# Post-norm attention and channel-mix layer on one core: value products in four runs a batch, zeroing in two portions, small stages at new steps

## The chip, the cores and the metric

The kernel runs on one core of one Trainium2 chip (trn2). The metric is the device time of one execution in microseconds (us); lower is better. TensorE is written PE in the profile, VectorE DVE, ScalarE ACT, GpSimd POOL, and SyncE SP; SP only issues DMAs here.

## The reference

One transformer layer on x of shape 8 x 512 x 128 in float32, with 16 heads of 8 elements.

```python
qkv = x @ w_attn + b_attn                      # 8 sequences, T = 512, C = 128
q, k, v = split(qkv)                           # 16 heads of 8
att = softmax(causal(q @ k.T / sqrt(8)))       # per head, 512 x 512
x = layernorm(x + (att @ v) @ w_proj + b_proj)
xr = mu_r * x + (1 - mu_r) * x_prev            # x_prev: the row before, in time
xk = mu_k * x + (1 - mu_k) * x_prev
out = sigmoid(xr @ W_r.T) * (square(relu(xk @ W_k.T)) @ W_v.T)
x = layernorm(x + out)
```

## The kernel before

The kernel takes the 8 sequences in turn. The attention of one is cut into `GROUPS = 4` groups of heads, two groups make a batch, and a group has `UNITS = 10` units. So a sequence has `STEPS = 40` steps, one unit each, and all engines run through the same 320 steps in program order. There is no scheduler: tables of numbers (`PE_AT`, `ACT_AT`, `DVE_AT`, `POOL_AT`) say at which step of a sequence an engine does a small stage, and semaphores join the engines.

At every step PE does the logits of one unit (`logits`, into `ex_ps`, two PSUM banks) and, `LEAD = 20` steps ahead, the products from which the row maxima come (`maxima`, into `mx_ps`, three banks). ACT takes the exponential of each unit (`exps`), so PE can be two units ahead of it. DVE reduces each unit of maxima (`reduce_maxima`), so PE can be three units ahead of it. The maxima of a group are split in two bf16 parts on POOL (`parts`), transposed on DVE (`maxima_turned`) and written by four DMAs into spare rows of the stacked queries `q_st` (`stack_maxima`), so that the later logits come out with the maximum subtracted.

When a group's ten exponentials are done, POOL zeroes what lies behind the causal diagonal (`group_zeroed`: six instructions, three for each half of the partitions, and a wait after each three). The semaphore `causal` counts them, and `squares_zeroed` says how many of them a value product needs. The value products of a batch (`weighted_values`, into `pv_ps`) are eight runs, i = 0 to 7, of eight matmuls, 32 output rows each; the widths of the runs are 512, 448, 64, 384, 128, 320, 192 and 256 columns. Table `PV_AT` puts them at steps 1, 3, 4, 5, 7, 8, 9 and 10 after the end of their batch. The sums go through ACT (`sums`), a transpose on PE (`Y0`, `Y1`) and a division on DVE (`normalise`).

The rest of a sequence is a chain of small stages, which runs in the steps of the next sequence: `ynT`, `proj`, a layer norm (`add1`, `stats1`, `aggregates1`, `deviations1`, `norm1`), `x1T`, `kT`, `r`, `squares`, `kv`, `gated`, `add2`, and a second layer norm (`stats2`, `aggregates2`, `deviations2`, `norm2`). The small PE stages share two PSUM banks (`sh_ps`). In the other direction, the queries and keys of the next sequence are made during the current one: `xT`, `q`, `k` on PE, then each is split in three bf16 parts, high on ACT (`highs`), mid on ACT (`mids`) after a subtraction on DVE (`rests`), low on POOL (`lows`). Each part goes by DMA into bands of `q_st` and `k_st` (`stack`), and at step 20 the first maxima product of the next sequence waits for all of them:

```python
if g == 0 and u == 0:
    wait(pe, q_stacked, b * Q_DMAS + Q_DMAS)
    wait(pe, k_stacked, b * K_DMAS + K_DMAS)
```

SP issues its DMAs in one fixed order. In sequence b that is: the turned maxima of group 1, the high parts of q and k, the mid parts, the turned maxima of group 2, the low part of q, the low part of k, the store of sequence b-2, the turned maxima of group 3, two loads, the turned maxima of the next group 0.

Of the kernel before, what the change touches and what calls it, by code (L numbers as in the profile page):

```python
# [11 lines left out]
P = 128  # L12
# [18 lines left out]
SIDES = 2  # L31
# [16 lines left out]
TURN_AT = 1  # L48
# [6 lines left out]
ACT_AT = {"xT": 2, "q": 4, "k": 6, "q_mid": 7, "k_mid": 8, "sums1": 11, "ynT": 15, "v": 20, "x1T": 25, "kT": 28,  # L55
          "r": 30, "sums0": 31}
DVE_AT = {"aggregates2": 0, "q": 5, "k": 7, "Y1": 13, "add1": 17, "stats1": 18, "stats1b": 19, "aggregates1": 20,
          "norm1": 22, "norm1b": 23, "Y0": 33, "gated": 35, "stats2": 38, "stats2b": 39}
POOL_AT = {"deviations2": 1, "residual": 2, "norm2": 3, "q_low": 8, "k_low": 9, "deviations1": 21, "squares": 29,
           "add2": 36}  # L60

SHARED_ORDER = sorted(PE_AT, key=PE_AT.get)
SHARED_BANK = {name: i % 2 for i, name in enumerate(SHARED_ORDER)} | {"wT": 0, "bp": 1}
HEAD_ORDER = "xT q k v wT bp".split()
TAIL_ORDER = ["Y1"]


def shared_uses():

    n, at = [0, 0], {}  # L70

    def use(b, name):
        n[SHARED_BANK[name]] += 1
        at[b, name] = n[SHARED_BANK[name]]

    for name in HEAD_ORDER:
        use(-1, name)
    for b in range(NB):
        for name in SHARED_ORDER:
            prev_missing = b == 0 and name in ("Y1", "ynT", "proj", "x1T", "kT", "r", "kv")  # L80
            next_missing = b == NB - 1 and name in ("xT", "q", "k", "v")
            if not (prev_missing or next_missing):
                use(b, name)
    for name in TAIL_ORDER:
        use(NB, name)
    return at


SHARED_USES = shared_uses()


# [5 lines left out]
def block_kernel(nc, x, w_attn, b_attn, w_proj, b_proj, W_r, W_k, W_v, mu_r, mu_k, out):  # L97
    with ExitStack() as ctx:
# [258 lines left out]
        def _(pe):  # L357
# [13 lines left out]
            def x_transposed(step_b, b):  # L371
                wait(pe, xin_loaded[b % 2], (b // 2 + 1) * 16)
                transpose4("xT", step_b, lambda t: x_in[b % 2][:, t, :])

            def queries(step_b):
                wait_read(pe, "xT", step_b)
                ps, full = bank("q", step_b)
                mm(ps[:, :], w_q[:, :], xT[:, :], start=True, stop=True).then_inc(full, 1)  # L378

            def keys(step_b):  # L380
                ps, full = bank("k", step_b)
                mm(ps[:, :], w_k[:, :], xT[:, :], start=True, stop=True).then_inc(full, 1)  # L382

            def values(step_b):

                w_v = w_in[:, 2 * C:3 * C].rearrange("p (n e d) -> p n e d", e=2, d=HD)
                ps, full = bank("v", step_b)
# [41 lines left out]
            def weighted_values(b, h, i, groups=(0, 1)):  # L429
# [667 lines left out]
```

## Time and profile before

| what | us |
|---|---|
| median of 2 runs | 431.66 (430.25 to 433.07) |
| the profiled execution | 426.53 |
| its span, first to last instruction | 424.8 |
| PE busy, DVE busy, ACT busy, POOL busy | 331.7, 272.7, 221.7, 203.9 |
| mean granted clock of PE, as a share of 2.4 GHz | 0.90 |

The busy times are shares of one span and say what each engine has to do; they don't say when. The profiled execution lies 5.1 us under the median of the two timed runs.

### The profile page before, as it was taken

The numbers are of one execution on the slowest core, as the hardware profiler recorded it, in microseconds if no ns is written. First come the engines' busy times: TensorE is split into PE (matmuls) and PEld (weight loads), VectorE is DVE, ScalarE is ACT, GpSimd is POOL, SyncE is SP. The second block draws the span as 40 slices with busy tenths as digits, with TensorE's granted clock in tenths as the row PEclk, the third lists the DMA queues.
The fourth block names the chain that finished last, engine by engine and source line by source line (L and its number), as shares of the span: only waits on it lengthen the run. The fifth ranks groups of instructions, "written<-read, shape, count | busy, mean of one in ns | idle before, by whom it ended". The sixth has DMA issues, their size and how long they took to land.

```text
span 424.8 us, 10479 instructions
## 1 busy us (share of the span) xinstructions
PE 331.7 (78%) x3817; PEld 148.0 (35%) x3817; DVE 272.7 (64%) x1299; ACT 221.7 (52%) x430; POOL 203.9 (48%) x404
## 2 busy tenths in 40 slices
PE   4379696969969795979878786979878886969853
PEld 1223142334523342343424342343424342324433
DVE  3388767676557758696749657686749656750244
ACT  3205755665537645675628454665628553644511
POOL 8131615162384525562585435561585436644641
PEclk9999687897979999899969897899969897879988
DMA  2611510131004210241004110241004100010000
GB/s 63 165 31 40 140 52 4 51 104 52 2 5 110 68 51 3 52 129 52 2 5 126 50 51 4 58 124 52 2 5 126 53 26 2 3 27 2 2 25 25
DMA packets 33115, 20.67 MB, mean 49 GB/s; under 512 B 7400, under 2 KB 33064, under 8 KB 33064
## 3 DMA queue, kind: packets, MB, share of 16 engines
q1 hardware_dynamic: 33064, 20.00, 17.6%
q8 instruction: 30, 0.49, 0.5%
q14 instruction: 21, 0.17, 0.1%
HBM read 4.72 MB, written 2.10 MB: 16 GB/s over the span
## 4 chain that ended last, share of the span: by engine, by line
PE 51%; DVE 14%; SPq 11%; POOL 7%; issue 6%; ACT 6%; DMA 5%; POOLq 0%; ACTq 0%; DVEq 0%
PE pv_ps L440 19%; PE ex_ps L424 11%; DVE masked L720 10%; SPq L282 8%; POOL probs L929 5%; PE sh_ps L368 4%; ACT probs L599 3%; SPq L291 3%; PE mx_ps L407 2%; PE sh_ps L378 2%; DMA k_st<-k_part 2%; PE sh_ps L390 2%; PE sh_ps L470 2%; PE sh_ps L466 2%; PE sh_ps L382 2%
## 5 line engine op out<-in xcount | busy, mean ns | idle before, releaser
L720 DVE CUSTOM_DVE_ANT_0 masked<-mx_ps,mask_wide 128x448 f32<-128x448 f32 (+7 forms) x512 | 207.3, 451 | 101.2 <-PE mx_ps L407 100.1
L599 ACT ACTIVATE probs<-ex_ps 128x512 f32<-128x512 f32 (+1 forms) x320 | 166.7, 556 | 97.4 <-PE ex_ps L424 93.5
L424 PE MATMUL ex_ps<-q_st,k_st 64*64 64x64 bf16 (+7 forms) x1024 | 118.7, 313 | 23.3 <-ACT probs L599 21.2
L407 PE MATMUL mx_ps<-k_st,q_st 64*64 64x512 bf16 (+7 forms) x1024 | 121.7, 322 | 17.2 <-DMA k_st<-k_part 10.8
L440 PE MATMUL pv_ps<-probs,vals 128*32 128x512 f32 (+7 forms) x1024 | 100.9, 474 | 26.4 <-POOL probs L929 26.4
L929 POOL TENSOR_SCALAR_AFFINE_SELECT probs<-probs 64x192 f32<-64x192 f32 (+2 forms) x212 | 92.5, 464 | 11.5 <-ACT probs L599 8.5
L424 PEld LDWEIGHTS ex_ps<-q_st,k_st 64*64 64x64 bf16 x1024 | 42.3, 109 | 126.2 <-ACT probs L599 80.3
L919 POOL CAST m_part<-m_max 128x16 bf16<-128x16 f32 x32 | 6.3, 197 | 113.9 <-DVE m_max L720 104.5
L407 PEld LDWEIGHTS mx_ps<-k_st,q_st 64*64 64x64 bf16 x1024 | 42.9, 110 | 33.8 <-DVE m_max L720 15.8
L720 DVE DVE_READ_ACCUMULATOR2_ANT m_max<- 128x1 f32 x512 | 42.3, 83 | 0.0
L440 PEld LDWEIGHTS pv_ps<-probs,vals 128*32 128x32 f32 x1024 | 21.5, 113 | 54.4 <-POOL probs L929 31.5
L955 POOL TENSOR_TENSOR q_part<-q_rest,q_part 128x512 bf16<-128x512 f32 x7 | 8.1, 1163 | 40.1 <-ACT q_part L621 40.1
L985 POOL TENSOR_SCALAR o_sb<-h,mv,rstd 128x128 f32<-128x128 f32 x28 | 21.9, 788 | 0.2 <-POOL rstd L968 0.2
L630 ACT ACTIVATE vals<-sh_ps 64x512 f32<-64x512 f32 x16 | 9.5, 591 | 20.4 <-PE sh_ps L390 20.3
L979 POOL TENSOR_TENSOR h<-gated,x 128x512 f32<-128x512 f32 x7 | 8.9, 1267 | 22.3 <-DVE gated L788 22.2
L968 POOL TENSOR_TENSOR rstd<-var_eps,exponent 128x4 f32<-128x4 f32 x14 | 14.5, 1039 | 1.2
L390 PE MATMUL sh_ps<-w_in,xT 128*64 128x64 f32 x256 | 13.3, 283 | 1.6 <-DVE k_rest L739 1.6
L757 DVE BATCH_NORM_STATS2 stats<-h 128x6 f32<-128x128 f32 x56 | 13.4, 282 | 1.5 <-POOL h L979 1.5
L390 PEld LDWEIGHTS sh_ps<-w_in,xT 128*64 128x64 f32 x256 | 12.0, 191 | 5.3 <-DVE k_rest L739 3.1
L746 DVE RECIPROCAL rden<-sh_ps 128x32 f32<-128x32 f32 x15 | 5.3, 353 | 12.9 <-PE sh_ps L368 12.9
L643 ACT ACTIVATE relu<-sh_ps 128x512 f32<-128x512 f32 x7 | 4.2, 597 | 15.5 <-PE sh_ps L467 15.5
L368 PE MATMUL sh_ps<-ident,yT 128*128 128x128 f32 x64 | 10.5, 286 | 1.8 <-ACT yT L608 0.7
(134 smaller groups left out, 343.7 us busy)
## 6 DMA issues: line engine op xcount, KB each, us to landing
q_st<-q_part SPq DMA_DIRECT2D x48, 128.0 KB
k_st<-k_part SPq DMA_DIRECT2D x48, 128.0 KB, 2.4
x_in<-in_L_attn_x_dram SPq DMA_DIRECT2D x8, 256.0 KB, 2.9
q_st<-m_turn SPq DMA_DIRECT2D x128, 2.0 KB
x_res<-in_L_attn_x_dram SPq DMA_DIRECT2D x8, 256.0 KB, 2.8
out_dram<-o_sb SPq DMA_DIRECT2D x7, 256.0 KB, 2.6
q_st<-zero_b SPq DMA_DIRECT2D x8, 32.0 KB
out_dram<-o_sb SPq DMA_DIRECT2D x2, 128.0 KB, 1.8
```

Of the source, the lines that this page charges most:

```text
L282: sp.dma_start(st[band::BANDS, :, :], part_of[:, part, :]).then_inc(sem_of, 16)
L368: last = pe.transpose(ps[:, t * P:(t + 1) * P], src(t), ident[:, :])
L390: last = mm(ps[half_rows(ab), j * BLK:(j + 1) * BLK], xT[:, j * BLK:(j + 1) * BLK], w_v[:, :, ab, :], start=True, stop=True)
L407: last = mm(ps[half_rows(ab), at:at + n], q_st[par][side_rows(s), slot, i * BLK:(i + 1) * BLK], k_st[par][side_rows(s), slot, 0:n], start= ...
L424: last = mm(ps[half_rows(ab), at:at + w], k_st[par][side_rows(s), slot, j * BLK:(j + 1) * BLK], q_st[par][side_rows(s), slot, j * BLK:T], ...
L440: last = mm(pv_ps[c * VW:(c + 1) * VW, j * BLK:T], vals[b % 2][:, 2 * c + h, j, :], probs[B % 2][:, gp, at:at + T - j * BLK], start=i == 0 ...
L599: act.activation(probs[B % 2][:, gp, u * T:u * T + w], ex_bank(n)[0][:, 0:w], ACT.Exp, scale=SCALE).then_inc(exp_done, 1)
L720: last = dve.tensor_tensor_reduce(out=masked[m % len(masked)][:, at:at + n], in0=mx_ps[m % MX_BANKS][:, at:at + n], in1=mask_wide[:, T - n ...
L757: dve.bn_stats(stats[i][:, t, :], src[:, t, :]).then_inc(bn[i], 1)
L929: pool.affine_select(out=squares, in_=squares, compare_op=ALU.is_ge, fill=0.0, base=0, pattern=[[0, count], [1, BLK]], channel_multiplier= ...
L968: pool.tensor_tensor(rstd[i][:, :], var_eps[i][:, :], exponent[:, :], ALU.pow).then_inc(rstd_ready[i], 1)
L985: pool.tensor_scalar(o_sb[:, t, :], h2[:, t, :], mv[1][:, t, 0:1], rstd[1][:, t:t + 1], ALU.subtract, ALU.mult).then_inc(o_done, 1)
```

## The change

The tables are written anew. A step number may now be negative (a stage for a sequence, done in the steps of the one before) or over 40 (done in the next sequence, or over 80, in the one after that), and `due` turns it into a sequence number. Nothing is computed differently.

```diff
-PV_AT = {1: 0, 3: 1, 4: 2, 5: 3, 7: 4, 8: 5, 9: 6, 10: 7}
-PE_AT = {"xT": 2, "q": 4, "k": 6, "Y1": 13, "ynT": 15, "proj": 17, "v": 20, "x1T": 25, "kT": 28, "r": 30, "Y0": 33,
-         "kv": 35}
+PV_AT = {4: (0, 1), 6: (2, 3), 8: (4,), 10: (5, 6, 7)}
+PE_AT = {"xT": -39, "q": -35, "k": -34, "v": -24, "Y0": 38, "Y1": 57, "ynT": 60, "proj": 62, "x1T": 72, "kT": 75,
+         "r": 75, "kv": 79}
...
+def due(table, name, n):
+
+    s, rest = divmod(n - table[name], STEPS)
+    first = 1 if table[name] < 0 else 0
+    last = NB - 2 if table[name] > STEPS else NB - 1
+    return s if rest == 0 and first <= s <= last else None
...
-                return 6 * G + (4 if j < 5 else 6)
+                return 6 * G + (2 if j < 5 else 6)
...
-            def group_zeroed(G):
-
-
-                wait(pool, exp_done, (G + 1) * UNITS)
-                for ab in range(2):
-                    zero_behind(G, ab, 0, T, UNITS)
-                    for s in range(SIDES):
-                        first = prob_col(1, s, 7)
-                        zero_behind(G, ab, first, prob_col(2, s, 6) - first, 3)
-                    pool.wait_ge(causal, 6 * G + 3 * (ab + 1))
+            def group_zeroed(G, second):
+
+
+                if not second:
+                    wait(pool, exp_done, (G + 1) * UNITS)
+                    for ab in range(2):
+                        zero_behind(G, ab, 0, T, UNITS)
+                        pool.wait_ge(causal, 6 * G + ab + 1)
+                else:
+                    for ab in range(2):
+                        for s in range(SIDES):
+                            first = prob_col(1, s, 7)
+                            zero_behind(G, ab, first, prob_col(2, s, 6) - first, 3)
+                        pool.wait_ge(causal, 6 * G + 2 * ab + 4)
```

In steps of the running sequence, counted from 0 to 39 (before, after): `xT` 2, 1; `q` 4, 5; `k` 6, 6; the mid parts 7 and 8, both 10; the low parts 8 and 9, both 10; `v` 20, 16; `Y1` 13, 17; `ynT` 15, 20; `proj` 17, 22; `norm1` 22 and 23, both 28; `x1T` 25, 32; `kT` 28, 35; `r` 30, 35; `Y0` 33, 38; `kv` 35, 39. Over the edge of the sequence go `gated` (35, then 1), `add2` (36, then 4), `stats2` (38 and 39, then 5 and 6); `aggregates2` moves from 0 to 10, `deviations2` from 1 to 10, `norm2` from 3 to 11. For the last sequence but one, `gated` and all behind it now come after step 319. The order in which SP issues its DMAs does not change.

On PE, at the start of the third sequence, this stands in a row before (step 1 with the first run of value products, then step 2):

```order
L424 MATMUL ex_ps<-q_st,k_st 64x512 [waits exp_done]
L424 MATMUL ex_ps<-q_st,k_st 64x512
L407 MATMUL mx_ps<-k_st,q_st 64x512 [waits mx_read]
L407 MATMUL mx_ps<-k_st,q_st 64x512
L440 MATMUL pv_ps<-probs,vals 32x512 [waits yT_done,causal]
L440 MATMUL pv_ps<-probs,vals 32x512 x3
L424 MATMUL ex_ps<-q_st,k_st 64x448 [waits exp_done]
L424 MATMUL ex_ps<-q_st,k_st 64x448
```

and in the changed kernel the first two runs stand together, three steps on, behind the pair of step 4:

```order
L421 MATMUL mx_ps<-k_st,q_st 64x384 [waits mx_read]
L421 MATMUL mx_ps<-k_st,q_st 64x384
L421 MATMUL mx_ps<-k_st,q_st 64x128 x2
L454 MATMUL pv_ps<-probs,vals 32x512 [waits yT_done,causal]
L454 MATMUL pv_ps<-probs,vals 32x512 x3
L454 MATMUL pv_ps<-probs,vals 32x448 [waits causal]
L454 MATMUL pv_ps<-probs,vals 32x448 x3
L438 MATMUL ex_ps<-q_st,k_st 64x384 [waits exp_done]
```

The three pairs of steps 2 to 4 moved ahead of the wait for `causal`, and no logits stand between the first two runs.

On POOL, at steps 8 to 9 of the second sequence, this stands before (`q_part` and `k_part` are the low parts, `m_part` the parts of the maxima, `probs` the zeroing):

```order
L955 TENSOR_TENSOR q_part<-q_rest,q_part 128x512 [waits q_mid]
L919 CAST m_part<-m_max 128x2x8 [waits m_turned,mx_read]
L921 TENSOR_TENSOR m_part<-m_max,m_part 128x2x8 [waits m_hi]
L929 AFFINE_SELECT probs<-probs 64x10x64 [waits exp_done]
L929 AFFINE_SELECT probs<-probs 64x3x64 x2
L929 AFFINE_SELECT probs<-probs 64x10x64 [waits causal]
L929 AFFINE_SELECT probs<-probs 64x3x64 x2
L955 TENSOR_TENSOR k_part<-k_rest,k_part 128x512 [waits k_mid,causal]
```

and after, at steps 9 to 11 of the third sequence, where the second layer norm's end comes in as well:

```order
L936 AFFINE_SELECT probs<-probs 64x10x64 [waits exp_done]
L936 AFFINE_SELECT probs<-probs 64x10x64 [waits causal]
L936 AFFINE_SELECT probs<-probs 64x3x64 [waits causal]
L936 AFFINE_SELECT probs<-probs 64x3x64
L936 AFFINE_SELECT probs<-probs 64x3x64 [waits causal]
L936 AFFINE_SELECT probs<-probs 64x3x64
L977 TENSOR_SCALAR var_eps<-mv 128x4 [waits mean_var2,causal]
L979 TENSOR_TENSOR rstd<-var_eps,exponent 128x4 [waits var_ready2]
L966 TENSOR_TENSOR q_part<-q_rest,q_part 128x512 [waits q_mid]
L966 TENSOR_TENSOR k_part<-k_rest,k_part 128x512 [waits k_mid]
L996 TENSOR_SCALAR o_sb<-h,mv,rstd 128x128 [waits rstd_ready2]
L996 TENSOR_SCALAR o_sb<-h,mv,rstd 128x128 x3
```

The low part of q moved from ahead of the zeroing to behind it, and two instructions of `deviations2` now stand ahead of both low parts.

## Rows read from the trace of the kernel before

**Rows 1.** The page, busy time of each engine and its share of the span.

```profile
PE 331.7 (78%) x3817; PEld 148.0 (35%) x3817; DVE 272.7 (64%) x1299; ACT 221.7 (52%) x430; POOL 203.9 (48%) x404
```

**Rows 2.** Who waited for whom: us in total, times, longest us.

```profile
PE pv_ps L440 <- POOL probs L929: 26.4, 10, 3.4
...
PE ex_ps L424 <- ACT probs L599: 21.2, 48, 0.9
...
PE mx_ps L407 <- DMA k_st<-k_part: 10.8, 6, 5.2
```

**Rows 3.** Instructions of PE in order of time: start us, us, what, [idle before].

```profile
73.44 1.93 PE L440 MATMUL pv_ps<-probs,vals 128*32 128x512 f32 x8 [2.44 <-POOL probs L929]
...
169.18 1.93 PE L440 MATMUL pv_ps<-probs,vals 128*32 128x512 f32 x8 [3.06 <-POOL probs L929]
...
358.36 1.93 PE L440 MATMUL pv_ps<-probs,vals 128*32 128x512 f32 x8 [3.07 <-POOL probs L929]
...
379.14 1.94 PE L440 MATMUL pv_ps<-probs,vals 128*32 128x512 f32 x8 [3.37 <-POOL probs L929]
```

**Rows 4.** Stretches: length, busy of PE, PEld, DVE, ACT, POOL, PEclk, DMA.

```profile
165.00:211.00 46.00, 37.77 (x478) 16.97 (x476) 33.01 (x165) 27.35 (x54) 24.36 (x46) 0.96 0.21 55
169.20:180.30 11.10, 11.10 (x124) 3.63 (x124) 6.28 (x29) 6.21 (x12) 6.57 (x10) 0.86 0.18 45
180.30:188.80 8.50, 6.50 (x94) 3.41 (x91) 8.09 (x39) 6.83 (x15) 5.06 (x10) 1.00 0.58 157
198.80:206.10 7.30, 6.59 (x68) 3.49 (x64) 2.53 (x12) 3.06 (x7) 4.21 (x9) 1.00 0.00 0
46.00:57.00 11.00, 8.73 (x100) 3.59 (x104) 6.45 (x36) 6.31 (x12) 6.14 (x14) 0.53 0.27 72
```

**Rows 5.** The chain that ended last: start us, us, what (pair, runs, joined runs).

```profile
172.96 0.89 PE pv_ps L440 x8
...
174.20 0.25 PE pv_ps L440 x8
...
181.26 0.33 PE ex_ps L424 x2
...
399.61 4.06 PE pv_ps L440 x64
```

**Rows 6.** POOL around the start and step 9 of a sequence.

```profile
166.90 2.85 POOL L929 TENSOR_SCALAR_AFFINE_SELECT probs<-probs 64x640 f32<-64x640 f32 x6
...
170.15 1.03 POOL L968 TENSOR_TENSOR rstd<-var_eps,exponent 128x4 f32<-128x4 f32 x1
...
172.43 3.13 POOL L985 TENSOR_SCALAR o_sb<-h,mv,rstd 128x128 f32<-128x128 f32 x4
...
184.43 1.16 POOL L955 TENSOR_TENSOR k_part<-k_rest,k_part 128x512 bf16<-128x512 f32 x1
```

**Rows 7.** SP's DMA issues there, and the page's row on landing (last number, us).

```profile
183.35 2.31 SPq L291 DMA_DIRECT2D q_st<-m_turn  x4
...
186.33 0.60 SPq L282 DMA_DIRECT2D k_st<-k_part  x1
...
k_st<-k_part SPq DMA_DIRECT2D x48, 128.0 KB, 2.4
```

**Rows 8.** PE at step 20 of two sequences.

```profile
188.83 0.40 PE L407 MATMUL mx_ps<-k_st,q_st 64*64 64x512 bf16 x2 [0.49 <-DMA k_st<-k_part]
189.16 1.15 PE L390 MATMUL sh_ps<-w_in,xT 128*64 128x64 f32 x32
...
237.06 0.53 PE L407 MATMUL mx_ps<-k_st,q_st 64*64 64x512 bf16 x2 [2.08 <-DMA k_st<-k_part]
237.52 1.97 PE L390 MATMUL sh_ps<-w_in,xT 128*64 128x64 f32 x32
```

**Rows 9.** DVE, the start of one unit and of the next.

```profile
182.43 0.58 DVE L720 CUSTOM_DVE_ANT_0 masked<-mx_ps,mask_wide 128x448 f32<-128x448 f32 x1
...
183.08 0.62 DVE L720 CUSTOM_DVE_ANT_0 masked<-mx_ps,mask_wide 128x448 f32<-128x448 f32 x1
```

More of the change, by code:

```diff
@@ L59 @@
[L59 to L63, printed above, removed]
-HEAD_ORDER = "xT q k v wT bp".split()
-TAIL_ORDER = ["Y1"]
-def shared_uses():
[L70 to L74, printed above, removed]
+AHEAD = {0: 0}
+PV_AT = {4: (0, 1), 6: (2, 3), 8: (4,), 10: (5, 6, 7)}
@@ new lines @@
+POOL_AT = {"q_low": -30, "k_low": -30, "residual": 1, "deviations1": 66, "squares": 75, "add2": 84, "deviations2": 90,
+           "norm2": 91}
+BEHIND = 80
+GROUP_AT = {"zero0": 9, "zero1": 10, "parts": 0, "turn": 2}
+SHARED_ORDER = tuple(PE_AT)
+HEAD_ORDER = "xT q k v wT bp".split()
+def due(table, name, n):
[3 more added lines that the diff above has]
+    return s if rest == 0 and first <= s <= last else None
@@ L76, in shared_uses, with use @@
+def shared_uses():
+    n, at, bank = [0, 0], {}, {"wT": 0, "bp": 1}
+    for i, name in enumerate(sorted(SHARED_ORDER, key=lambda name: (PE_AT[name] % STEPS, SHARED_ORDER.index(name)))):
+        bank[name] = i % 2
+    def use(s, name):
+        n[bank[name]] += 1
+        at[s, name] = n[bank[name]]
     for name in HEAD_ORDER:
-        use(-1, name)
-    for b in range(NB):
+        use(0, name)
+    for step in range(NB * STEPS + BEHIND):
         for name in SHARED_ORDER:
[L80 to L89, printed above, removed]
+            s = due(PE_AT, name, step)
+            if s is not None:
+                use(s, name)
+    use(NB - 1, "Y1")
+    return at, bank
+SHARED_USES, SHARED_BANK = shared_uses()
 def wait(eng, sem, value):
@@ L811, in _ @@
             dve.wait_ge(mask_ready, 3)
[L813 to L814 removed]
+            for n in range(-LEAD, EXPS + BEHIND):
                 m = n + LEAD
@@ L1061, in _ @@
-            deviations(1, LAST - 1)
-            ffn_normed(LAST - 1)
+            wait_read(pool, "bp", 0)
+            for n in range(2 * UNITS - LEAD - 1, EXPS + BEHIND):
+                G, rest = divmod(n + LEAD + 1 - GROUP_AT["parts"], UNITS)
+                if rest == 0 and 2 <= G <= NB * GROUPS:
+                    parts(G - 1)
+                for second in range(2):
+                    G, rest = divmod(n - GROUP_AT[f"zero{second}"], UNITS)
+                    if rest == 0 and 0 <= G < TAIL_GROUP:
+                        group_zeroed(G, second)
+                G, u = divmod(n, UNITS)
+                if TAIL_GROUP <= G < NB * GROUPS and u % SIDES:
+                    unit_zeroed(G, u // SIDES)
+                if (b := due(POOL_AT, "deviations2", n)) is not None:
+                    deviations(1, b)
+                if (b := due(POOL_AT, "norm2", n)) is not None:
+                    ffn_normed(b)
+                if (b := due(POOL_AT, "residual", n)) is not None:
+                    residual_biased(b)
+                if (b := due(POOL_AT, "q_low", n)) is not None:
+                    lows(0, b)
+                if (b := due(POOL_AT, "k_low", n)) is not None:
+                    lows(1, b)
+                if (b := due(POOL_AT, "deviations1", n)) is not None:
+                    deviations(0, b)
+                if (b := due(POOL_AT, "squares", n)) is not None:
+                    squares(b)
+                if (b := due(POOL_AT, "add2", n)) is not None:
+                    ffn_added(b)
```

392 lines of the change are left out of this document (177 added, 215 removed).

## The prediction

> **What bounds the kernel now.** I began with busy times [rows 1]: TensorE has work for 78% of the span, and no engine is saturated. So the question is when TensorE stands still. The list of waits [rows 2] gives three answers on TensorE's own row: 26.4 us in 10 waits for GpSimd's zeroing, 21.2 us in 48 short waits for ScalarE's exponentials, 10.8 us in 6 waits for the stacked keys (the longest, 5.2 us, in the prologue). VectorE, at 64%, is not the bound over the whole, but it may be in parts.
>
> TensorE in order of time [rows 3] shows the first value run of a sequence entered after 2.4 to 3.1 us of idleness, seven times; the last batch but one has it with 3.37. From 73.44 to 358.36 are six sequences, 47.5 us each. Each of these runs then takes 1.93 us. Two things therefore cost time at a sequence's start: the wait, and a clock that has fallen. The stretch behind the wait, 169.2 to 180.3, has a mean granted clock of 0.86 where its neighbours have 1.00 [rows 4], so 11.1 x 0.14 = 1.6 us are lost there.
>
> The windows [rows 4] also show how the work alternates. From 180.3 to 188.8 (steps 10 to 20) VectorE is busy for 8.09 of 8.5 us and TensorE for 6.50: VectorE leads. From 198.8 to 206.1, where `kT` and `r` stand among value runs, TensorE is busy for 6.59 of 7.3 and VectorE for only 2.53. The whole sequence holds 37.8 us of TensorE and 33.0 us of VectorE in 46. Its floor is TensorE; what is above it is bad mixing, the two waits and the fallen clock.
>
> **The change, part by part.** All sums are for one sequence of steady state and then times the sequences.
>
> *Value runs from step 4.* The first run needs the zeroing of its last group. The six zeroing instructions take 2.85 us [rows 6], behind some 0.45 us of `parts`; the first portion is now two of six, the wide ones. In the old order the run needed four of six. Two of six would be 0.95 us, and by squares (20 of 32) it is 1.8; I take 1.5, so 2.0 us after the last exponential. TensorE spends the time from step 0 to step 4 on five pairs of 0.33 us [rows 5] and `xT`, about 2.3 us, and VectorE's lag holds it back further. So the wait of 3.1 us at the start, and that of about 1 us in the middle, come to between 0 and 0.5 us. I take 0. The stall is not all gain: the pairs now run there no faster than VectorE reads. It takes 0.65 us a unit [rows 9], four units and `gated` (0.7) are 3.3 us against 2.0 for TensorE up to step 3, so 1.3 us of idleness come back. Then the clock doesn't fall at this place: 1.6 us gained.
>
> *Joined runs.* A run of 448 columns takes 0.89 us and one of 64 takes 0.25 [rows 5], so a column costs 1.67 ns and a run 0.14 us beside that. Eight runs (2304 columns) are 3.84 + 8 x 0.14 = 4.98 us; the last batch, where nothing stands between them, took 4.06 [rows 5]. A join is thus worth 0.92 / 7 = 0.13 us. Four joins a batch and two batches a sequence give 1.0 us; its bounds are 0 (if other engines lead there) and 1.0. The Trainium skill, TensorEngine Tiling (Array Packing), Key Properties, says that a change of tiling mode drains the engine; between a run (128*32) and the pairs (64*64) the mode changes. By that rule the gain stays whatever else is late, and the trace agrees with 0.13 us for each join.
>
> *`kT` and `r` together at step 35.* This was the TensorE-heavy stretch of steps 28 to 30, beside two value runs, with VectorE idle for 4.8 of 7.3 us [rows 4]. They go among steps 31 to 39, where VectorE had led. It keeps VectorE idle for some 2 us, since `kT` and `r` hold TensorE for nearly 4 us and three banks give VectorE 2 us of work. I count this part through the floor below, not as a term.
>
> *The operands of the next sequence.* This is where time comes back. Step 9's last exponential releases, on GpSimd in this order: `parts` (0.3 still to do), the zeroing with two waits more (2.85 + 0.1), `deviations2` (0.23 + 1.03 and gaps, 1.35), the low part of q and that of k (1.16 each) [rows 6]. That is 6.9 us, and the key DMA lands 2.4 us after its issue [rows 7], so 9.3 us. The other way into that DMA, from the mid parts at step 10 through SP's queue (four issues of 0.62, the turned maxima 2.31 [rows 7], the low part of q 0.6, then 2.4) comes out the same. Before, the low part of k started at 184.43, right behind the zeroing, so that exponential was done by 184.43 - 2.95 - 0.45 = 181.0; the product went on at 188.83 [rows 8], 7.8 us later. TensorE's work from step 10 to step 20 was 6.50 us [rows 4]. `v` (1.15 [rows 8]) and two more value runs come in, `ynT` and `proj` go out, which by widths is even; I take 6.4. So it stands still for 2.9 us in steps 11 to 20, part of it because VectorE leads there, nearly all the rest at one wait of about 2 us. What is queued behind that wait is TensorE's `ynT` and `proj`, and all logits. After a wait of 2.08 us here in one sequence the clock fell [rows 8]: `v` took 1.97 us and not 1.15. I charge 1.3 us for that in every sequence. Bounds: 0 if the clock holds, and 5.2 us, the loss of the first sequence's stretch from 46 to 57, where it stood at 0.53 [rows 4]. I take the value nearest to the case of 237 us, which has the same cause and length.
>
> *Rest of GpSimd.* `norm2` (3.13 us [rows 6]) now follows the low parts, and ends 10.1 us after that exponential; the middle batch's first zeroing ends at 12.1, its first value run is due at 12.6 to 13.5. Cover: steps 20 to 23. Without it, each us of lateness would be one of TensorE's.
>
> *Edges.* For the last sequence but one, `gated` to `norm2` come behind the loop. GpSimd's `add2` no longer stands between the last zeroings, but `norm2` ends about 0.5 us later than the next thing that GpSimd owes the final layer norm. I charge 0.5 us. `AHEAD` and the numbering of the shared banks cost nothing: each bank is read steps before its next use.
>
> **The sum.** TensorE's work in a sequence: 37.8 - 1.6 (clock) - 1.0 (joins) = 35.2. Idle: steps 0 to 3 1.3; steps 11 to 20 2.9; steps 20 to 23, VectorE again, 0.6; fallen clock 1.3; short waits for ScalarE, now 21.2 / 8 = 2.6 a sequence, half of them outside the stretches counted, 1.3. Together 42.6 us against 47.5. Six sequences between the first and the last give 29.4. The first gives 1 us (its operands come later too, by about 1.5). The last, from 358.36 on, has no operands to wait for: 3.37 us of wait and twice 1.6 us of clock less about 1 us of VectorE, 5.5. With the 0.5 us at the end, 35.4: the profiled 426.5 goes to 391. The median of the two timed runs lies 5 us above the profiled execution; that may be chance, and I take half, **394 us**.
>
> **Rivals.** *Operands and clock (the wait at step 20 carries the lower clock into the value runs, as at 46 to 57 us).* For it: a stretch led by VectorE right ahead of a 2 us wait, just as there. Against it: the sequence at 237 us recovered within 4 us. It would cost about 3 us more a sequence: 394 + 7 x 3 = 415. The Trainium skill, TensorE: Matmul & The Clock Gate, A second HAM failure mode, describes this, a clock that keeps falling and rising when TensorE idles briefly between groups of matmuls.
>
> *The stall is replaced (the change doesn't do what it says).* VectorE's lag at step 0 or GpSimd behind `norm2` makes the value runs wait anyway, 1.5 us twice a sequence, and the bursts of 2 us starve ScalarE: 3 x 8 = 24 us, so 418. For it: VectorE and ScalarE can be only three and two units behind. Against it: the margins worked out above, 0.5 to 1.5 us.
>
> *All goes well.* Clock holds at step 20, and VectorE's lag overlaps more: 40.3 us a sequence, 378.
>
> *Slower.* Half of TensorE's work falls under the lower clock in each sequence, from step 11 through the middle batch's runs: 17 us of work at 0.53 take 32, less 6 us of idleness that this fills, so 9 more a sequence: 42.6 + 9 = 51.6 against 47.5, about 455 us. It decides from 6 us lost a sequence. Against it: only one stretch in the trace, of 11 us, is like this.
>
> **How the numbers follow.** Forecast 0.60; operands and clock 0.16; stall replaced 0.10; all well 0.10; slower 0.04. The forecast's own spread, from the bounds of joins, clock and the wait at the starts, is 384 to 405. For 8 in 10 the range has to take in most of the first two rivals and stop above part of the best case: 380 to 415. A measurement of this kernel tells about 2% from no change, 423 us here. Faster by more than that: nearly all but the slow rival and the upper ends of two others, 0.90; within 2% 0.06; slower 0.04.
>
> **What would show it.** Right: the first run of a sequence at 1.06 us and with no more than 0.5 us of idleness for zeroing; a wait for stacked keys at step 20 of 1.5 to 2.5 us in each sequence, some with `v` at nearly 2 us; starts of sequences 41 to 44 us apart; a whole batch's value runs 0.5 us shorter. Wrong: waits for the zeroing still above 10 us in total, or the wait at step 20 above 3 us, or a mean granted clock under 0.87.

## The result and the profile after

| kernel | median us (lowest to highest) | ratio to before, 95% interval | profiled execution |
|---|---|---|---|
| before | 430.26 (424.79 to 433.07, 10 runs) | | 426.53 |
| changed | 398.31 (395.71 to 400.83, 11 runs) | 0.930 [0.925, 0.935] | 400.73 |

The kernel is faster by 7%. The forecast was 394 us with a range of 380 to 415. All ratios of this document leave out executions over 1.5% above the fastest one of their kernel, so a ratio can differ by some thousandths from the quotient of the medians beside it.

The page of the changed kernel, its busy times (against [rows 1]):

```profile
PE 315.9 (79%) x3817; PEld 156.2 (39%) x3817; DVE 270.9 (68%) x1299; ACT 220.2 (55%) x430; POOL 206.4 (52%) x404
```

TensorE has 15.8 us less work for the same instructions. Who waited for whom (against [rows 2]), us in total, times, longest:

```profile
PE ex_ps L438 <- ACT probs L613: 25.8, 64, 0.9
PE mx_ps L421 <- DMA k_st<-k_part: 13.5, 3, 7.2
PE mx_ps L421 <- issue: 8.0, 3, 2.8
PE ex_ps L438 <- DMA q_st<-m_turn: 4.5, 5, 1.1
PE mx_ps L421 <- DMA q_st<-q_part: 3.2, 2, 1.6
...
PE pv_ps L454 <- POOL probs L936: 0.2, 1, 0.2
```

Two rows of before that belong beside them:

```profile
PE mx_ps L407 <- DMA q_st<-q_part: 3.0, 2, 1.6
PE ex_ps L424 <- DMA q_st<-m_turn: 1.2, 1, 1.2
```

The wait for the zeroing went from 26.4 us to 0.2. The waits at step 20 grew: leave out the prologue's 7.2 us and the rows of `mx_ps` and `m_turn` hold 22.0 us. Before they held 9.8 (10.8, 3.0 and 1.2, less the prologue's 5.2). (The lines called "issue" are the same product at the same step, with no releaser that the profile shows.)

TensorE in order of time, the first value run of some sequences (against [rows 3]) and the products at step 20 between them (against [rows 8]): start us, us, what, [idle before].

```profile
75.58 1.82 PE L454 MATMUL pv_ps<-probs,vals 128*32 128x512 f32 x16 [0.23 <-POOL probs L936]
...
162.65 1.82 PE L454 MATMUL pv_ps<-probs,vals 128*32 128x512 f32 x16
...
177.62 0.40 PE L438 MATMUL ex_ps<-q_st,k_st 64*64 64x512 bf16 x2 [0.40 <-ACT probs L613]
181.16 0.64 PE L421 MATMUL mx_ps<-k_st,q_st 64*64 64x512 bf16 x2 [3.13 <-DMA k_st<-k_part]
...
183.76 2.07 PE L472 MATMUL sh_ps<-w_o,ynT 128*128 128x128 f32 x8
...
206.92 1.82 PE L454 MATMUL pv_ps<-probs,vals 128*32 128x512 f32 x16
...
336.81 1.82 PE L454 MATMUL pv_ps<-probs,vals 128*32 128x512 f32 x16
```

From 75.58 to 336.81 are six sequences: 261.2 us, 43.5 each, against 47.5. The two joined runs enter without idleness and take 1.82 us for 960 columns. What is new is the hole of 3.13 us at 181.16. The windows around it (against [rows 4]; the same columns) show what follows it:

```profile
162.65:206.92 44.27, 37.27 (x483) 18.56 (x477) 32.56 (x161) 27.11 (x54) 24.42 (x46) 0.92 0.21 57
162.60:173.00 10.40, 9.36 (x132) 3.36 (x124) 8.51 (x44) 6.90 (x14) 4.57 (x8) 1.00 0.34 89
173.00:181.10 8.10, 4.30 (x86) 2.48 (x78) 5.48 (x30) 5.74 (x12) 7.79 (x13) 1.00 0.34 91
181.10:186.80 5.70, 5.64 (x46) 3.48 (x47) 2.98 (x11) 2.02 (x4) 3.92 (x9) 0.50 0.18 47
```

TensorE is busy for 4.30 of 8.10 us ahead of the products, and behind the wait it runs for 5.70 us at a granted clock of 0.50, its lower level of 1.2 GHz. `proj` (L472) takes 2.07 us there. In five of the six sequences it took 2.07 us, in the other 1.56; before it took 1.16 in all.

The end of step 9 on ScalarE and VectorE, then GpSimd and SyncE's queue in that sequence (against [rows 6, 7]) show why the keys are late:

```profile
169.83 0.39 ACT L613 ACTIVATE probs<-ex_ps 128x256 f32<-128x256 f32 x1
169.96 0.74 DVE L750 SCALAR_TENSOR_TENSOR k_rest<-sh_ps,b_k,k_part 128x512 f32<-128x512 f32 x1
171.30 0.09 DVE L731 DVE_READ_ACCUMULATOR2_ANT m_max<- 128x1 f32 x1
```

```profile
171.45 0.20 POOL L926 CAST m_part<-m_max 128x16 bf16<-128x16 f32 x1 [5.60 <-DVE m_max L731]
...
171.90 3.08 POOL L936 TENSOR_SCALAR_AFFINE_SELECT probs<-probs 64x640 f32<-64x640 f32 x6
175.07 0.23 POOL L977 TENSOR_SCALAR var_eps<-mv 128x4 f32<-128x4 f32 x1
175.39 1.03 POOL L979 TENSOR_TENSOR rstd<-var_eps,exponent 128x4 f32<-128x4 f32 x1
176.41 1.15 POOL L966 TENSOR_TENSOR q_part<-q_rest,q_part 128x512 bf16<-128x512 f32 x1
177.52 1.15 POOL L966 TENSOR_TENSOR k_part<-k_rest,k_part 128x512 bf16<-128x512 f32 x1
```

```profile
173.97 2.31 SPq L305 DMA_DIRECT2D q_st<-m_turn  x4
...
178.70 0.57 SPq L296 DMA_DIRECT2D k_st<-k_part  x1
```

The last exponential of the group ended at 170.22. `parts` started at 171.45, only when VectorE had reduced the unit of step 9 (171.39), and the two subtractions of `rests` (0.75 and 0.74 us) stood two units ahead of that on VectorE; the one of q had moved from step 5 to step 7. From 171.45 on GpSimd has no pause, and the low part of k is the seventh thing in the row. Its DMA is issued at 178.70 and the product goes on at 181.16, 2.46 us later. Over the whole way from that exponential TensorE is busy for 6.63 of 10.96 us:

```profile
170.20:181.16 10.96, 6.63 (x128) 3.60 (x124) 8.28 (x44) 8.32 (x17) 9.24 (x16) 1.00 0.44 119
```

### The profile page after: what moved, and what is told of

It is laid out like the page before. It is cut to its first block, busy times and chain, and to the rows that moved or that the text cites. A ratio compares the mean times of both kernels' runs of the same rounds, so it can differ in the third digit from the quotient of the medians.

```text
span 399.0 us, 10488 instructions
## 1 busy us (share of the span) xinstructions
PE 315.9 (79%) x3817; PEld 156.2 (39%) x3817; DVE 270.9 (68%) x1299; ACT 220.2 (55%) x430; POOL 206.4 (52%) x404
## 4 chain that ended last, share of the span: by engine, by line
PE 49%; ACT 12%; POOL 9%; issue 8%; DVE 8%; SPq 7%; DMA 6%; POOLq 0%; DVEq 0%; ACTq 0%
PE pv_ps L454 14%; PE ex_ps L438 10%; ACT probs L613 7%; DVE masked L731 5%; POOL probs L936 5%; SPq L296 5%; PE mx_ps L421 4%; PE sh_ps L472 3%; DMA q_st<-q_part 3%; PE sh_ps L382 3%; PE sh_ps L392 3%; PE sh_ps L480 2%; PE sh_ps L481 2%; PE sh_ps L503 2%; PE sh_ps L484 2%
## 5 line engine op out<-in xcount | busy, mean ns | idle before, releaser
L731 DVE CUSTOM_DVE_ANT_0 masked<-mx_ps,mask_wide 128x448 f32<-128x448 f32 (+7 forms) x512 | 203.5, 451 | 72.0 <-PE mx_ps L421 68.1
L438 PE MATMUL ex_ps<-q_st,k_st 64*64 64x512 bf16 (+7 forms) x1024 | 115.1, 313 | 34.1 <-ACT probs L613 25.8
L421 PE MATMUL mx_ps<-k_st,q_st 64*64 64x512 bf16 (+7 forms) x1024 | 119.5, 324 | 27.6 <-DMA k_st<-k_part 13.5
L438 PEld LDWEIGHTS ex_ps<-q_st,k_st 64*64 64x64 bf16 x1024 | 42.4, 110 | 111.9 <-ACT probs L613 72.1
L454 PE MATMUL pv_ps<-probs,vals 128*32 128x512 f32 (+7 forms) x1024 | 77.4, 423 | 0.2 <-POOL probs L936 0.2
L421 PEld LDWEIGHTS mx_ps<-k_st,q_st 64*64 64x64 bf16 x1024 | 43.0, 112 | 43.0 <-issue 26.0
L454 PEld LDWEIGHTS pv_ps<-probs,vals 128*32 128x32 f32 x1024 | 25.0, 111 | 30.9 <-issue 20.6
L977 POOL TENSOR_SCALAR var_eps<-mv 128x4 f32<-128x4 f32 x14 | 3.3, 233 | 34.2 <-issue 24.7
L985 POOL TENSOR_TENSOR kact<-relu 128x512 f32<-128x512 f32 x7 | 7.3, 1041 | 15.6 <-issue 13.3
L602 ACT ACTIVATE ynT<-sh_ps 128x512 f32<-128x512 f32 x7 | 4.2, 598 | 19.8 <-PE sh_ps L382 19.8
L472 PE MATMUL sh_ps<-w_o,ynT 128*128 128x128 f32 x56 | 14.0, 429 | 0.1
L472 PEld LDWEIGHTS sh_ps<-w_o,ynT 128*128 128x128 f32 x56 | 12.1, 318 | 2.9 <-ACT ynT L602 2.9
L622 ACT ACTIVATE yT<-pv_ps 128x512 f32<-128x512 f32 x16 | 9.5, 592 | 4.7 <-PE pv_ps L454 4.7
```

Source lines behind the costliest of these rows:

```text
L421: last = mm(ps[half_rows(ab), at:at + n], q_st[par][side_rows(s), slot, i * BLK:(i + 1) * BLK], k_st[par][side_rows(s), slot, 0:n], start= ...
L438: last = mm(ps[half_rows(ab), at:at + w], k_st[par][side_rows(s), slot, j * BLK:(j + 1) * BLK], q_st[par][side_rows(s), slot, j * BLK:T], ...
L454: last = mm(pv_ps[c * VW:(c + 1) * VW, j * BLK:T], vals[b % 2][:, 2 * c + h, j, :], probs[B % 2][:, gp, at:at + T - j * BLK], start=i == 0 ...
L472: last = mm(ps[:, t * P:(t + 1) * P], ynT[:, t * P:(t + 1) * P], w_o[:, :], start=True, stop=True)
L731: last = dve.tensor_tensor_reduce(out=masked[m % len(masked)][:, at:at + n], in0=mx_ps[m % MX_BANKS][:, at:at + n], in1=mask_wide[:, T - n ...
```

## The experiments

Twelve more kernels ran. Each ratio is to the kernel before as it ran beside them on the same chip: kernels 1 to 4 on one chip (before 427.69 us), 5 to 8 on another (426.93), 9 to 12 on a third (429.05). Kernels of different chips are compared by their ratios. Where a diff shows table entries alone, the rest of the line is as it was.

| kernel | median us | ratio, 95% interval |
|---|---|---|
| 1 old small stages, new runs and portions | 402.68 | 0.940 [0.935, 0.945] |
| 2 runs from step 1 | 438.62 | 1.024 [1.017, 1.032] |
| 3 no joins | 394.78 | 0.923 [0.916, 0.929] |
| 4 deviations behind the low parts | 391.83 | 0.915 [0.907, 0.923] |
| 5 low parts ahead of the zeroing | 391.78 | 0.920 [0.915, 0.926] |
| 6 zeroing in one | 398.61 | 0.936 [0.929, 0.942] |
| 7 r apart from kT | 393.68 | 0.925 [0.920, 0.930] |
| 8 as 5, no joins | 390.97 | 0.919 [0.913, 0.926] |
| 9 before, runs one a step from step 4 | 406.75 | 0.945 [0.937, 0.953] |
| 10 as 4 and 7 together | 386.03 | 0.903 [0.898, 0.907] |
| 11 as 5, low parts issued by ScalarE | 377.44 | 0.883 [0.879, 0.887] |
| 12 as 11, r apart | 375.54 | 0.879 [0.873, 0.884] |

**1. The runs and the zeroing alone.** The kernel before, with the new value runs and the new order of the zeroing (the two wide instructions first, all six still at step 9; left out below), and all small stages where they were.

```diff
-PV_AT = {1: 0, 3: 1, 4: 2, 5: 3, 7: 4, 8: 5, 9: 6, 10: 7}
+PV_AT = {4: (0, 1), 6: (2, 3), 8: (4,), 10: (5, 6, 7)}
...
-                return 6 * G + (4 if j < 5 else 6)
+                return 6 * G + (2 if j < 5 else 6)
```

> The kernel before with two parts of the change alone: the value products in four runs at steps 4, 6, 8 and 10, and the zeroing in two portions; all small stages stay where they were. Theory A (the gain comes from TensorE no longer standing before the zeroing at a batch's first run, with the fallen clock behind it, and from the joins): most of the 32 us come, 404 to 414 us, and the first run of a sequence starts without idleness. Rival B (the gain comes from the small stages' new steps, kT and r among the steps that VectorE led): 420 us or more.

Measured 0.940 and 402.7 us, just below the expected band: some 60 of the 70 thousandths that the whole change gives. The waits for zeroing are 0.7 us in total. The new steps of the small stages bring only the last per cent. They also bring the wait at step 20: without them it comes to 4.5 us in the whole kernel (k_part and q_part, the prologue left out), with them to 22.0.

**2. The start step back.** The changed kernel with its joined runs from step 1.

```diff
-PV_AT = {4: (0, 1), 6: (2, 3), 8: (4,), 10: (5, 6, 7)}
+PV_AT = {1: (0, 1), 4: (2, 3), 7: (4,), 10: (5, 6, 7)}
```

> The changed kernel with the four runs one to three steps earlier, at steps 1, 4, 7 and 10, everything else as changed. Theory A: the first run waits for the zeroing again, 1.5 to 2.5 us at a sequence's start and some at its middle, so 408 to 418 us. Rival B: the place of the runs is of no weight, 396 to 402 us.

It was slower than before, by 1.7 to 3.2%, and far slower than the 408 to 418 us that I had expected. A sequence of this kernel, then 10 us around step 20 (windows, columns as above), and the joined runs of its middle batch:

```profile
173.02:221.71 48.69, 39.24 (x477) 18.21 (x477) 32.68 (x161) 27.26 (x53) 24.33 (x45) 0.89 0.19 52
190.00:200.00 10.00, 6.22 (x38) 2.16 (x39) 2.74 (x11) 3.34 (x8) 7.54 (x14) 0.66 0.20 53
```

```profile
196.43 2.99 PE L454 MATMUL pv_ps<-probs,vals 128*32 128x512 f32 x16 [0.52 <-POOL probs L936]
```

The waits for GpSimd's zeroing are back (17.4 us in 12), and here they meet the waits for operands at step 20. TensorE does 6.22 us of work in 10, at a clock of 0.66, and the joined pair takes 2.99 us. So the changed kernel depends on the late start of the runs. Its joins moved to step 1 as well; what share of the loss is theirs and what that of the new small stages, no run separates.

**3. No joins.** One run a step, from step 4 to step 11.

```diff
-PV_AT = {4: (0, 1), 6: (2, 3), 8: (4,), 10: (5, 6, 7)}
+PV_AT = {4: (0,), 5: (1,), 6: (2,), 7: (3,), 8: (4,), 9: (5,), 10: (6,), 11: (7,)}
```

> The changed kernel with the eight value runs at steps 4 to 11, one a step, so no two stand together. Theory A (a join is worth 0.13 us of TensorE's time, and TensorE leads in those steps): 4 x 15 joins fall away, 8 us, so 403 to 407 us. Rival: VectorE or the wait at step 20 takes the difference up, and the even spread feeds ScalarE better, 394 to 400 us.

The theory fell: the kernel without joins is no slower (0.923, and the intervals overlap). Yet the joins do on TensorE about what was said of them. The busy time of the value products alone, from 60 to 370 us, of the changed kernel and then of the one without joins:

```profile
60.00:370.00 310.00, 71.89 (x956) 22.77 (x948) 0.92 0.19 50
```

```profile
60.00:370.00 310.00, 84.67 (x968) 19.09 (x964) 0.93 0.19 50
```

Here the kernel without joins has twelve matmuls more in the window. Over its whole execution TensorE is busy for 325.6 us, against 315.9 in the changed kernel, for the same 3817 instructions and at the same mean granted clock (0.885). So 60 joins save 9.7 us, 0.16 each, and nothing arrives. The rows of the third sequence, joined and not joined, tell where it goes:

```profile
169.49 0.30 PE L438 MATMUL ex_ps<-q_st,k_st 64*64 64x256 bf16 x2 [0.51 <-ACT probs L613]
170.20 1.50 PE L454 MATMUL pv_ps<-probs,vals 128*32 128x320 f32 x24
```

```profile
170.67 0.64 PE L454 MATMUL pv_ps<-probs,vals 128*32 128x256 f32 x8
...
177.07 0.40 PE L438 MATMUL ex_ps<-q_st,k_st 64*64 64x512 bf16 x2 [0.50 <-DMA q_st<-m_turn]
179.92 0.64 PE L421 MATMUL mx_ps<-k_st,q_st 64*64 64x512 bf16 x2 [2.45 <-issue]
```

With joins TensorE then waits for ScalarE (0.51 us; 25.8 against 19.1 us over the whole kernel). Its eight runs end 9.05 us after the first began (162.65 to 171.70), without joins 9.35 (161.96 to 171.31). And the rest is lost at step 20, where the keys come when they come: 18.51 us after the first run with joins (162.65 to 181.16), 17.96 without (161.96 to 179.92).

**4. The deviations behind the low parts.** GpSimd does `deviations2` of the changed kernel two steps later and `norm2` one step later.

```diff
-"deviations2": 90, "norm2": 91
+"deviations2": 92, "norm2": 92
```

> The changed kernel with deviations2 and norm2 at step 12, that is behind the low parts of q and k on GpSimd. Theory A (at step 20 TensorE waits for the stacked keys, and GpSimd's row of work decides when they come): they come 1.35 us earlier in the five sequences that have deviations2, so 7 us and up to 5 more of clock, 386 to 392 us. Rival (the mid parts and SP's queue decide, which I had put at the same time): 396 to 400 us.

Measured 0.915 against 0.930: 1.5%, some 6 us, at the upper end of what was expected. The product at step 20:

```profile
176.13 0.40 PE L421 MATMUL mx_ps<-k_st,q_st 64*64 64x512 bf16 x2 [1.79 <-DMA k_st<-k_part]
```

The wait is 1.34 us shorter, just what the two instructions and their gaps took in the changed kernel (175.07 to 176.41). The lower clock still follows it, `proj` taking 2.07 or 2.08 us in every sequence.

**5. The low parts ahead of the zeroing.** The mid parts two steps and one step earlier, the low parts behind them, the zeroing and `deviations2` one step later.

```diff
-"q_mid": -30, "k_mid": -30, "q_low": -30, "k_low": -30, "zero0": 9, "zero1": 10, "deviations2": 90
+"q_mid": -32, "k_mid": -31, "q_low": -32, "k_low": -31, "zero0": 10, "zero1": 11, "deviations2": 91
```

> The changed kernel with the mid parts at steps 8 and 9, the low parts at 8 and 9 and the zeroing's two portions at 10 and 11 behind them, deviations2 and norm2 at step 11. Theory A (the stacked keys at step 20 hang on GpSimd's row behind the exponential of step 9): the low parts now don't wait for that zeroing, only SP's queue is left, and the keys land about 2 us earlier in all seven sequences; 14 us and some clock, 382 to 388 us. Rival (ScalarE and VectorE lose at steps 8 and 9 what is won, and SP's queue holds the low parts back): 390 us or more.

391.8 us, as the rival had it. At 176.76 the product still waits 1.29 us for the keys. SyncE's queue of this kernel:

```profile
171.33 2.31 SPq L305 DMA_DIRECT2D q_st<-m_turn  x4
173.68 0.58 SPq L296 DMA_DIRECT2D q_st<-q_part  x1
174.31 0.60 SPq L296 DMA_DIRECT2D k_st<-k_part  x1
```

From 164.90 on it issues one DMA behind another. The low part of k was written by 170.96 (GpSimd, 169.80 with 1.16 us), and waits in the queue until 174.31, mostly behind the four DMAs of the turned maxima. That the queue is the reason, and not ScalarE and VectorE, which the rival named as well, is what kernel 11 tests.

**6. The zeroing in one.** The old order of the six instructions, the first run again behind four of them, in the changed kernel.

```diff
-                return 6 * G + (2 if j < 5 else 6)
+                return 6 * G + (4 if j < 5 else 6)
...
                     for ab in range(2):
                         zero_behind(G, ab, 0, T, UNITS)
-                        pool.wait_ge(causal, 6 * G + ab + 1)
-                else:
-                    for ab in range(2):
                         for s in range(SIDES):
                             first = prob_col(1, s, 7)
                             zero_behind(G, ab, first, prob_col(2, s, 6) - first, 3)
-                        pool.wait_ge(causal, 6 * G + 2 * ab + 4)
+                        pool.wait_ge(causal, 6 * G + 3 * (ab + 1))
```

> The changed kernel with the zeroing's six instructions in the old order again, so that the first value run needs four of them and not two. Theory A: the zeroing in portions is worth only what the first run would wait, about 0.7 us at the seven starts of sequences and nothing at their middles, 401 to 405 us. Rival: step 4 is late enough for either order, 396 to 400 us.

398.6 us, 0.936 [0.929, 0.942]. The waits for the zeroing come to 0.8 us in total. Beside a start at step 4 the two portions are worth nothing that these runs tell.

**7. `r` apart from `kT`.** Two steps later on TensorE, one on ScalarE.

```diff
-"kT": 75, "r": 75    (PE_AT)      "kT": 75, "r": 76    (ACT_AT)
+"kT": 75, "r": 77    (PE_AT)      "kT": 75, "r": 77    (ACT_AT)
```

> The changed kernel with r two steps behind kT (step 37) and not beside it. VectorE stands still for 3.2 us beside the two together. Theory A (that idleness costs, since VectorE leads again in steps 36 to 43): 1 us in each sequence, 389 to 395 us. Rival (TensorE and ScalarE hold the time there, or kv at step 39 then waits for the gate): 397 to 404 us.

0.925 [0.920, 0.930], half a per cent below the changed kernel, not told apart by the intervals. VectorE waits for maxima 60.6 us and not 68.1; the wait at step 20 stays 3.08 us.

**8. Early low parts, no joins.** Edits 3 and 5 together (the mid parts and `deviations2` as in 5):

```diff
-PV_AT = {4: (0, 1), 6: (2, 3), 8: (4,), 10: (5, 6, 7)}
+PV_AT = {4: (0,), 5: (1,), 6: (2,), 7: (3,), 8: (4,), 9: (5,), 10: (6,), 11: (7,)}
-"q_low": -30, "k_low": -30, "zero0": 9, "zero1": 10
+"q_low": -32, "k_low": -31, "zero0": 10, "zero1": 11
```

> The edit of the early low parts and, with it, the eight value runs one a step at steps 4 to 11. The joins saved nothing in the changed kernel. Theory A (their 0.13 us each was taken up by the wait at step 20 in a sequence's first half and by ScalarE's starving in both): with the wait at step 20 shorter the joins are worth more, so this one is slower than the early low parts alone by 1 to 3 us. Rival (bursts of value runs cost ScalarE more than the joins save, whatever comes at step 20): faster than it by 1 us or more.

391.0 us, as kernel 5, so neither of the two expectations came. Where the keys come a little earlier, joins still neither give nor take.

**9. Only the start step, in the kernel before.** One run a step, old zeroing, old small stages.

```diff
-PV_AT = {1: 0, 3: 1, 4: 2, 5: 3, 7: 4, 8: 5, 9: 6, 10: 7}
+PV_AT = {4: 0, 5: 1, 6: 2, 7: 3, 8: 4, 9: 5, 10: 6, 11: 7}
```

> The kernel before with one change: its eight value runs stand one a step at steps 4 to 11 and not from step 1. Zeroing in its old order (the first run still asks for four of six instructions), all small stages old. Theory (the step at which the runs start carries the gain, neither joins nor portions do): as fast as the first experiment, which had joins and portions besides: 0.935 to 0.950 of before, 400 to 406 us, with under 4 us of waits for GpSimd's zeroing. Rival (the portions matter where the small stages are old): each first run waits about 1 us more for the fourth zeroing instruction, 15 starts, and 0.955 to 0.975 of before, 408 to 416 us, with 8 to 15 us of waits for the zeroing.

0.945 [0.937, 0.953]: within the theory's band as a ratio, and just above it with the median of all executions, 406.75 us. The waits for the zeroing are 2.3 us, from 26.4, in an execution of 407.0 us, though the first run still asks for four of six:

```profile
PE pv_ps L440 <- POOL probs L929: 2.3, 4, 1.3
```

So one line of numbers gives 55 of the 70 thousandths; the ratios of kernels 9 and 1 overlap.

**10. Deviations late and `r` apart.** Edits 4 and 7 together:

```diff
-"deviations2": 90, "norm2": 91, "r": 75
+"deviations2": 92, "norm2": 92, "r": 77
```

> The changed kernel with two edits at once: deviations2 and norm2 at step 92 (behind the low parts on GpSimd), and r at step 77, two steps behind kT. Apart they gave 391.8 and 393.7 us. Theory (they act in different places, step 20 and step 35, and add up): 386 to 390 us, 0.903 to 0.913 of before, waits of VectorE for maxima under 62 us. Rival (what r apart saves is only taken from the wait at step 20): no better than the first alone, 391 to 394 us, 0.914 to 0.924, with the wait for the stacked keys longer than 1.8 us.

386.0 us, 0.903 [0.898, 0.907]: the two add up, as the theory said, and VectorE waits for maxima 55.4 us. Apart they are 0.015 and 0.005 below the changed kernel, together 0.027.

**11. The low parts by ScalarE's queue.** Kernel 5, with the two last DMAs issued by ScalarE behind its exponentials of steps 12 and 15.

```diff
                 stack_maxima(b, 2)
-                if b + 1 < NB:
-                    for which in range(2):
-                        stack(which, 2, b + 1)
...
+            def low_stacked(i, b):
+                wait(act, low[i], b + 1)
+                st, part_of, sem_of = ((q_st[b % 2], q_part, q_stacked), (k_st[b % 2], k_part, k_stacked))[i]
+                for band, band_part in enumerate((Q_PARTS, K_PARTS)[i]):
+                    if band_part == 2:
+                        act.dma_start(st[band::BANDS, :, :], part_of[:, 2, :]).then_inc(sem_of, 16)
...
+                for i, at in enumerate((-28, -25)):
+                    if (b := due({"low": at}, "low", n)) is not None:
+                        low_stacked(i, b)
```

> The fifth experiment (low parts at step 9, GpSimd's zeroing behind them) with the two DMAs of the low parts issued by ScalarE behind its exponentials of steps 12 and 15, and no longer by SyncE behind the four DMAs of turned maxima. Theory (the order of SyncE's queue held the keys in the fifth experiment): the wait for k_part at step 20 falls from 1.29 us to under 0.5, what is left is up to 0.5 us for the turned maxima, TensorE's granted clock stays at 1.00 there, and the time falls to 379 to 386 us, 0.888 to 0.905 of before. Rival (the issues cost ScalarE what they save, 1.2 us a sequence, or the maxima's DMAs take over as the last to land): 388 to 393 us, 0.908 to 0.921, with as much wait at step 20 under another name.

377.4 us, 0.883 [0.879, 0.887]: 12% faster than before, 5% faster than the changed kernel, and faster than the theory's band. So SyncE's queue had held the keys in kernel 5. Its rows: (their line numbers are those of its own code, where L435, L418, L451 and L469 are the changed kernel's L438, L421, L454 and L472) ScalarE's issue of the keys, TensorE at step 20 and at the middle batch, and the window of a whole sequence.

```profile
165.15 0.55 ACTq L639 DMA_DIRECT2D k_st<-k_part  x1
```

```profile
168.49 0.40 PE L435 MATMUL ex_ps<-q_st,k_st 64*64 64x512 bf16 x2 [0.40 <-DMA q_st<-m_turn]
168.65 0.40 PE L418 MATMUL mx_ps<-k_st,q_st 64*64 64x512 bf16 x2
...
171.15 1.16 PE L469 MATMUL sh_ps<-w_o,ynT 128*128 128x128 f32 x8
...
174.25 1.82 PE L451 MATMUL pv_ps<-probs,vals 128*32 128x512 f32 x16 [1.37 <-POOL probs L943]
```

```profile
153.52:193.87 40.35, 34.39 (x483) 17.09 (x477) 32.48 (x161) 27.01 (x54) 24.34 (x46) 1.00 0.23 62
```

The wait for keys is gone in all six sequences, the granted clock is 1.00 throughout this one, and `proj` takes 1.16 us. In one other sequence the joined pair of the middle batch took 2.07 us (133.65), behind a wait of 0.93 us for the turned maxima at 128.47, so the clock is not safe everywhere. A sequence takes 40.35 us against 44.27, and 2.88 of the 3.92 us are less TensorE work for the same instructions. A small new wait stands at the middle batch, 1.37 us, since GpSimd comes to the zeroing there only behind `norm2` and `parts`:

```profile
169.03 3.13 POOL L1003 TENSOR_SCALAR o_sb<-h,mv,rstd 128x128 f32<-128x128 f32 x4 [0.18 <-POOL rstd L986]
...
172.57 3.08 POOL L943 TENSOR_SCALAR_AFFINE_SELECT probs<-probs 64x640 f32<-64x640 f32 x6
```

This is the cover that the prediction named under `norm2`, now gone: the exponentials arrive sooner and GpSimd does not. The Trainium skill, DMA: Bandwidth & Descriptors, Issuing engines are not separate DMA queues, says that issuing from several engines saves only the issuing sequencer's time, usually small beside the DMA. The trace agrees in kind: the landing of the keys took 3.1 us from ScalarE (page's row of issues) and 2.4 from SyncE, nothing is saved there. It differs in weight, since the time saved in SyncE's queue decides the clock of the next 6 us.

**12. The same, `r` apart.** Edits 11 and 7 together:

```diff
-"r": 75
+"r": 77
```

> The kernel of the run before it with r two steps behind kT as well. If r apart saves VectorE's idleness at step 35 and nothing else takes it, 2 to 4 us less than the run before it, 376 to 383 us or 0.882 to 0.898 of before. If the wait at step 20 takes it, the same within 1 us.

375.5 us, 0.879 [0.873, 0.884], the fastest by its median; a sequence takes 39.86 us (152.74 to 192.60). Against kernel 11 the intervals overlap, so the 2 to 4 us that `r` apart was to save are not told from nothing here either.

## Why the prediction was right, and where it was not

**Direction and mechanism: right.** The wait for zeroing at the start (taken as 0) is 0.2 us in total. The stretch behind it has a clock of 1.00 and the joined pair takes 1.82 us, so the 1.6 us of clock came back. Kernels 9 and 2 show that the start step carries this: with step 4 alone 5.5% are gained, with step 1 in the new kernel the gain turns into 2.4% of loss.

**Step 20: right place, size too small.** The step "nearly all the rest at one wait of about 2 us" and the term "I charge 1.3 us" for the fallen clock were mis-sized. Measured are waits at the product of 3.13 and 3.10 us in two of the six sequences, and of 1.63, 2.44, 2.79 and 2.81 in the others, which have another 0.7 to 1.1 us for the turned maxima just ahead. Behind them the mean granted clock was 0.50 to 0.53 over 5.1 to 5.6 us in five of the six and 0.64 in the other; in the third sequence 2.9 us were lost by it, not 1.3. The wait of 3.13 us has passed the 3 us that I named as a sign of being wrong.

The rows of the third sequence give the parts. The largest is `parts`: the forecast had it under way when the last exponential ended, with 0.3 us still to do, and it started 1.23 us after that end. That is 1.4 us of waiting for VectorE which I had put at nothing. The zeroing with its gap took 3.17 us (171.90 to 175.07) and not 2.95. So the product went on 10.9 us after that exponential and not 9.3. TensorE had 6.6 us of work in that time (6.4 forecast), and stood still for 4.3 us and not 2.9.

Kernel 4 took out one link (1.34 us) and the wait fell by as much, which shows that GpSimd's row sets it. The other way in, SyncE's queue, which I had worked out to come out the same, was the earlier one here: it was through the turned maxima at 176.28 (173.97 with 2.31) and then had to wait for GpSimd. Kernel 5 took GpSimd out of the way and found that queue next. Of the rivals, "operands and clock" was the one that reality leaned to: the lower clock reached into the middle batch's joined runs in three of six sequences (2.04, 2.25 and 2.35 us and not 1.82). One sign could not come: `v` stands ahead of this wait, at step 16, and took 1.15 us in all six sequences. What ran at the lower clock was `ynT` and `proj`.

**Joins: the time saved on TensorE is not time of the kernel.** I took 1.0 us a sequence, the upper bound, where the lower one of 0 is what kernels 3 and 8 show. The Trainium skill's rule in TensorEngine Tiling (Array Packing), Key Properties, on the drain at a change of mode fits the 9.7 us of busy time that the joins take away; my "by that rule the gain stays whatever else is late" was wrong. A gain on TensorE ends at the next thing that TensorE waits for, here ScalarE within two steps and the keys at step 20.

**`kT` and `r` together.** VectorE stood still for 3.2 us there (expected some 2):

```profile
201.06 0.49 DVE L731 CUSTOM_DVE_ANT_0 masked<-mx_ps,mask_wide 128x320 f32<-128x320 f32 x1 [3.21 <-PE mx_ps L421]
```

Kernels 7, 10 and 12 are each a little faster than their neighbours without it, none of them clearly alone.

**The portions.** The forecast let the first run go after 1.5 us of the 2.85 us of zeroing, and counted on that for its wait of 0. Kernel 6 shows that step 4 is late enough for four of six as well.

**The sum.** The span shrank by 25.8 us (424.8 to 399.0), where 35.4 was forecast. Six sequences gave 23.7 (forecast 29.4). The third holds 37.27 us of TensorE's work and 7.00 of idleness; the forecast had 36.5, the fallen clock included, and 6.1. The last, from its first run to the end, gave 4.25 (66.4 to 62.2; forecast 5.5 less 0.5). The first was to give 1 and lost 2.1: its first value run starts at 75.58 and not at 73.44. Its mid parts were issued from 46.76 on against 44.58, its product at step 20 came at 55.75 against 52.64, and its joined pair at 58.56 took 3.30 us. I had named that lateness (1.5 us) and netted it with gains that this sequence doesn't have. The median landed nearer to the forecast (398.3 against 394) than the profiled execution did (400.7 against 391), since the median of before lies 3.7 us above its profiled execution and that of the changed kernel 2.4 below its own. That nearness is luck. What is not settled is why kernels 4 and 7 together gave somewhat more than the sum of each; the intervals are as wide as the surplus.

## What to carry to other kernels

Find which queue's step sets the arrival of an operand, and count what stands ahead of it on each engine that it passes, the engine that releases the first link and SyncE's list of DMAs included: here moving two DMAs to another engine's queue was worth more than all new tables of small stages. Time taken off the leading engine is worth nothing if its next wait is set by a chain that doesn't contain that work; a wait costs more than its length where the clock falls behind it. When a start is moved later, try it alone first, since most of the gain may be in that one number.

## What the hardware showed

A wait of only 1.79 us (kernel 4, 176.13) was followed by a mean granted clock of 0.62 over the next 4.4 us; in kernel 11 a wait of 0.40 us at the same place, and one of 1.37 us ahead of the middle batch, left it at 1.00. In kernel 5 a wait of 1.29 us at step 20 was followed by 0.50 over the next 5.2 us, so the length of the wait alone doesn't decide.

```profile
176.40:180.80 4.40, 4.37 (x42) 2.90 (x40) 3.01 (x11) 1.88 (x4) 4.18 (x9) 0.62 0.21 60
```

The wait at step 20 of the changed kernel's third sequence thus cost about twice its own length: 3.13 us of idleness, and 2.85 us more for the work behind it, 5.70 us at half speed. The Trainium skill, TensorE: Matmul & The Clock Gate, A second HAM failure mode, describes a loss of this kind, from a clock that falls and comes back between bursts; the trace agrees, with 2.07 against 1.16 us for one and the same `proj`.
